# One block in place of two: key splitting and attention core of layers 2 and 3

## The chip, the cores and the metric

The kernel runs on one core of a Trainium2 chip. The metric is the device time of one execution in microseconds (us). Each engine runs its own instruction stream: PE multiplies matrices, DVE and ACT work on vectors, POOL does small vector work, and SP issues the DMA transfers. They order each other through semaphores.

## What is computed

The reference is a four-layer Perceiver. Each layer adds a cross attention, a self attention and a feed-forward stage to a state `x` of 256 rows and 256 columns. The change touches the cross attentions of layer 2 (softmax over all keys) and of layer 3 (softmax over the 32 largest scores of each row). Both project queries and keys with a bias; there are 16 heads of width 16, 256 queries and 4096 keys:

```python
def _L2_xattn_ref(queries, keys, values, Wq, bq, Wk, bk, Wv, bv, Wo, bo):
    ...
    q = (queries @ Wq + bq).reshape(B, L, N_HEADS, HEAD_DIM).transpose(0, 2, 1, 3)
    k = (keys @ Wk + bk).reshape(B, S, N_HEADS, HEAD_DIM).transpose(0, 2, 1, 3)
    ...
    scores = jnp.einsum('bhld,bhsd->bhls', q, k) * SCALE
    weights = jax.nn.softmax(scores, axis=-1)
    out = jnp.einsum('bhls,bhsd->bhld', weights, v)
    ...
def _L3_xattn_ref(x, knowledge_embeddings, Wq, bq, Wk, bk, Wv, bv, Wo, bo):
    ...
    scores = jnp.einsum('bhsd,bhnd->bhsn', Q, K) / SCALE
    topk_scores, topk_indices = jax.lax.top_k(scores, k)
    sparse_weights = jax.nn.softmax(topk_scores, axis=-1)
    ...
```

## The kernel before

The program is written as a row of blocks. In a block each engine has its own list of instructions; at the end of a block all engines meet, and none begins the next block before all have come. Inside a block they order each other with counters (semaphores that only rise) alone.

**The front.** A cross attention of layer 2 or 3 begins with a layer norm and then calls `biased_heads`, which calls `split_columns` (L1607): one block over 18 items, 2 of 256 columns for the queries and 16 of 512 columns for the keys. For an item PE makes the projection in one of PSUM banks 0 to 3 (L1688); ACT adds the bias and writes it as `full` in float32 (L1642) and as the first bfloat16 part (L1643); DVE makes the second and third part (L1654, L1655, L1656); SP stores the parts to DRAM, `query_parts` or `key_parts` (L1666). `full` and `part` are rings of 5, so ACT waits for the stores of the item 5 before. In between SP reads the split queries back into SBUF in stacked form (L1741), and late in the block the stacked keys of heads 0 and 1 (`EARLY = 2`, L1539). At the block's end SP waits until all stores and the queries have landed (L1677 and the line after it).

**The core.** Layer 2 goes on with `exponentials` (L1746), layer 3 with `largest` (L2348), each mostly one block. SP fetches the keys of heads 2 to 15 in a ring of 5 (layer 3: 4). PE first makes a lead of score tiles of 128 queries by 512 keys (`rows`, L1787 and L2404; a head has 16 tiles, and the lead is 22 tiles in layer 2 and 26 in layer 3) in two banks in turn, 4 and 5 in layer 2, 0 and 1 in layer 3. DVE takes the maximum of each tile (L1882) or its largest values (L2567); PE makes tile r only when DVE is done with tile r-2. Then come 128 steps. A step of layer 2 has the shifted scores of 4 key tiles (`shift`, L1811), the exponentials on ACT (L1859), the mixing with the values (`mix`, L1819) and two more score tiles; a step of layer 3 has besides the distances (L2425) with their penalties (L2487, L2442). `shift` of layer 2 writes banks 0 to 3. The first step needs the row maxima of head 0, which go from DVE over POOL and a transpose on PE back to DVE (`place`, L1892 and L2576).

```python
                def shift(i):
                    h, g = divmod(i, GROUPS)
                    if i == 0:
                        pe.wait_ge(*keys.ones_in())
```

The scratch tiles `full`, `left` and `part` of the front were given back before the core took its own (`pT`, `strips`, `cand` and others). After the core come short blocks (sum of the strips, division, output projection), then the rest of the layer. Values of layers 2 and 3 are made earlier, beside other blocks, so `values.share` is empty in these two layers. Layers 0 and 1 have another front (`norm_and_split`) in a block of its own.

Of the kernel before, what the change touches and what calls it, by code (L numbers as in the profile page):

```python
# [1606 lines left out]
def split_columns(core, jobs, values, queries, keys):  # L1607

    nc = core.nc
    items = [(emit, store, i, width, bias[:, i // (n // DT):i // (n // DT) + 1])
             for emit, store, n, width, bias in jobs for i in range(n)]
    RING = 5
    made, whole, rest = (core.counter(x) for x in ("made", "whole", "rest"))
    stored = [core.counter(f"part_stored{i}") for i in range(RING)]
    with core.scratch() as sb:
        full = sb("full", [P, RING, BANK])
        left = sb("left", [P, 2, BANK])
        part = sb("part", [P, PARTS, RING, BANK], BF16)  # L1620

        with core.block() as block:
            @block.tensor
            def _(pe):
                pe.wait_ge(*core.context_in)
                for i, (emit, _, j, _, _) in enumerate(items):
                    if i >= 4:
                        pe.wait_ge(*whole.reached(i - 3))
                    emit(j, core.bank[i % 4]).then_inc(*made.step())
                    for v in values.share(i, len(items)):  # L1630
                        values.make(pe, v, banks=(4, 5))

            @block.scalar
            def _(act):
                for i, (_, _, _, width, bias) in enumerate(items):
                    r = i % RING
                    act.wait_ge(*made.reached(i + 1))
                    if i >= RING:
                        act.wait_ge(*rest.reached(i - RING + 1))
                        act.wait_ge(*stored[r].reached(stores_by(i - RING, RING)))  # L1640
                    src = core.bank[i % 4][:, 0:width]
                    nc.scalar.activation(full[:, r, 0:width], src, ACT.Identity, bias=bias)  # L1642
                    nc.scalar.activation(part[:, 0, r, 0:width], src, ACT.Identity, bias=bias).then_inc(*whole.step())  # L1643
                    for v in values.share(i, len(items)):
                        values.keep(act, v, banks=(4, 5))

            @block.vector
            def _(dve):
                chain = Chain(dve, core.counter("dve_chain"))
                for i, (_, _, _, width, _) in enumerate(items):  # L1650
                    r = i % RING
                    dve.wait_ge(*whole.reached(i + 1))
                    l = left[:, i % 2, 0:width]
                    chain(nc.vector.tensor_tensor(l, full[:, r, 0:width], part[:, 0, r, 0:width], ALU.subtract))  # L1654
                    chain(nc.vector.tensor_copy(part[:, 1, r, 0:width], l))  # L1655
                    nc.vector.tensor_tensor(part[:, 2, r, 0:width], l, part[:, 1, r, 0:width], ALU.subtract).then_inc(*rest.step())  # L1656

            @block.sync
            def _(sp):
                keys.ones(sp)  # L1660
                landed = lambda i: stored[i % RING].reached(stores_by(i, RING))
                half = DT + (len(items) - DT) // DT
                for i, (_, store, j, width, _) in enumerate(items):
                    sp.wait_ge(*rest.reached(i + 1))
                    for dst, src in store(j, part[:, :, i % RING, 0:width]):
                        sp.dma_start(dst, src).then_inc(*stored[i % RING].step(16))  # L1666
                    if i == DT + 1:
                        for q in range(DT):
                            sp.wait_ge(*landed(q))
                        queries.fetch(sp)  # L1670
                    if i == half + 1:
                        for k in range(half - RING, half):
                            sp.wait_ge(*landed(k))
                    if i > half and keys.fetched < EARLY:
                        keys.fetch(sp)
# [70 lines left out]
def exponentials(core, oT, qs, keys, values, scale):  # L1746
# [13 lines left out]
    here = keys.fetched > 0  # L1760
    waiting = min(values.early + WAITING, ST)
    rest = ST - waiting
    with core.scratch() as sb:
# [4 lines left out]
        with core.block() as block:  # L1768
            @block.sync
# [10 lines left out]
            def _(pe):  # L1780
# [176 lines left out]
def cross(core, w, heads, scale, attention):  # L1957

    kd, qd = core.key_parts, core.query_parts
    with core.scratch() as sb:  # L1960
# [19 lines left out]
        with core.scratch() as sb2:  # L1980
# [6 lines left out]
            if heads is biased_heads:  # L1987
                keys = Keys(core, sb2("ks", [STACK + rows, ring, S], BF16), kd, ring)
                heads(core, store_k, store_q, w, values, queries, keys)
            else:  # L1990
# [901 lines left out]
```

## Time and profile before

| | |
|---|---|
| median of 3 runs | 2110.33 us (2107.04 to 2115.17) |
| the profiled execution | 2113.56 us, its span 2111.8 us |
| busy share of the span | PE 85%, DVE 61%, ACT 48%, PEld 49%, POOL 8% |
| mean granted PE clock | 0.905 |
| front of layer 2, from first to last work | 1043.7 to 1082.6 us |
| core block of layer 2 begins | 1088.7 us |
| front of layer 3, from first to last work | 1448.2 to 1489.5 us |
| core block of layer 3 begins | 1495.6 us |

Busy shares are means over stages that have different limits, so they don't tell what a piece of time is worth; the timeline around the two places and the waits do. PEld is the weight load of PE. SPq and PEq are an engine's sequencer: a wait for "PEq L105" is a wait at the end of a block.

### The profile page before, as it was taken

Reading aid. Unit: us, or ns where it says so; the run is one execution under the profiler, and the core shown is the slowest. Engines: PE = TensorE matmul, PEld = TensorE weight load, DVE = VectorE, ACT = ScalarE, POOL = GpSimd, SP = SyncE. Lnnn points to the kernel's source line nnn. Section 1 sums busy time; section 2 is a strip of 40 time slices with the busy share of each in tenths; the row PEclk is TensorE's granted clock in tenths of the full one; section 3 lists DMA queues with packets and bytes.
Section 4 is the critical chain, followed back from the end, with each engine's and each line's share of the span. In section 5 each row is a group of like instructions: output and inputs, shape, how many; then the busy total and the mean of one; then the engine's idle time right before and its main releaser. Section 6 shows DMA issues by size and latency. Waiting matters only on the chain. (4 is left out here: it accounts for less than half of the span.)

```text
span 2111.8 us, 32513 instructions
## 1 busy us (share of the span) xinstructions
PE 1795.3 (85%) x11841; PEld 1044.8 (49%) x11884; DVE 1281.5 (61%) x3407; ACT 1020.2 (48%) x1559; POOL 159.6 (8%) x478
## 2 busy tenths in 40 slices
PE   4669998987499987899979998788599999937499
PEld 3544444666144446688724444544144444414388
DVE  3958884657588843322378885335788888447300
ACT  2636665528366652111236665314177777805122
POOL 1410000001100000000000000000012212100000
PEclk9889999999599986799979999899599999958699
DMA  4352320002632201254173320544412121000332
GB/s 135 90 130 61 61 51 21 1 19 83 152 61 61 51 12 40 88 188 147 49 202 61 61 51 1 181 159 128 113 31 46 31 46 31 2 3 1 111 128 85
DMA packets 97398, 156.86 MB, mean 74 GB/s; under 512 B 18930, under 2 KB 80685, under 8 KB 90608
## 3 DMA queue, kind: packets, MB, share of 16 engines
q1 hardware_dynamic: 97232, 154.71, 27.5%
q8 instruction: 97, 1.59, 0.3%
q14 instruction: 69, 0.57, 0.1%
HBM read 127.18 MB, written 27.00 MB: 73 GB/s over the span
## 5 line engine op out<-in xcount | busy, mean ns | idle before, releaser
L2567 DVE MAX8 I-16942cand<-psum 128x8 f32<-128x128 f32 x1024 | 232.9, 290 | 48.3 <-PE psum L2404 44.5
L1882 DVE TENSOR_REDUCE I-1122pm<-psum 128x1 f32<-128x512 f32 x256 | 172.3, 691 | 39.2 <-PE psum L1787 36.2
L1882 DVE TENSOR_REDUCE I-6502pm<-psum 128x1 f32<-128x512 f32 x256 | 172.7, 691 | 38.0 <-PE psum L1787 34.2
L1882 DVE TENSOR_REDUCE I-12200pm<-psum 128x1 f32<-128x512 f32 x256 | 172.7, 691 | 30.2 <-PE psum L1787 26.4
L2487 ACT ACTIVATE I-16940penalty<-psum 128x1024 bf16<-128x1024 f32 x128 | 131.1, 1024 | 105.8 <-PE psum L2425 105.1
L1859 ACT ACTIVATE I-6500pT<-psum 128x1024 f32<-128x1024 f32 x128 | 131.1, 1024 | 87.3 <-PE psum L1811 86.9
L1859 ACT ACTIVATE I-12198pT<-psum 128x1024 f32<-128x1024 f32 x128 | 131.1, 1024 | 79.6 <-PE psum L1811 79.2
L1859 ACT ACTIVATE I-1120pT<-psum 128x1024 f32<-128x1024 f32 x128 | 131.0, 1024 | 62.6 <-PE psum L1811 62.1
L2494 ACT ACTIVATE I-16941p<-psum 128x1024 f32<-128x1024 f32 x128 | 130.3, 1018 | 2.3 <-PE psum L2442 2.0
L149 PE MATMUL psum<-wv,ctxT 128*128 128x256 f32 x384 | 109.6, 450 | 16.4 <-PEq L105 16.4
L1787 PE MATMUL psum<-I-6499ks,I-5813qs 96*128 96x512 bf16 x256 | 104.1, 409 | 22.1 <-DMA I-6499ks<-key_parts 20.1
L1787 PE MATMUL psum<-I-11868ks,I-11867qs 96*128 96x512 bf16 x256 | 104.1, 409 | 15.2 <-PEq L105 13.2
L2404 PE MATMUL psum<-I-16602ks,I-16600qs 96*128 96x512 bf16 x256 | 90.4, 410 | 22.2 <-PEq L105 13.3
L149 PEld LDWEIGHTS psum<-wv,ctxT 128*128 128x128 f32 x384 | 86.3, 230 | 37.5 <-issue 21.4
L1787 PE MATMUL psum<-I-1119ks,I-204qs 96*128 96x512 bf16 x256 | 97.6, 385 | 4.3 <-DVE I-1122pm L1882 4.1
L1819 PE MATMUL psum<-I-12198pT,vp 128*32 128x256 f32 x1024 | 82.4, 393 | 0.5 <-ACT I-12198pT L1859 0.5
L1819 PE MATMUL psum<-I-6500pT,vp 128*32 128x256 f32 x1024 | 82.3, 393 | 0.5 <-ACT I-6500pT L1859 0.5
L1819 PE MATMUL psum<-I-1120pT,vp 128*32 128x256 f32 x1024 | 81.8, 391 | 0.8 <-ACT I-1120pT L1859 0.8
L2450 PE MATMUL psum<-I-16941p,vp 128*32 128x256 f32 x1024 | 81.8, 391 | 0.5 <-ACT I-16941p L2494 0.5
L2425 PE MATMUL psum<-I-16601qt,I-16602ks 100*128 100x256 bf16 x512 | 78.6, 276 | 2.2 <-ACT I-16940penalty L2487 1.1
L2435 PE MATMUL psum<-I-16600qs,I-16602ks 99*128 99x256 bf16 x512 | 78.1, 275 | 0.7 <-ACT I-16941p L2494 0.5
L1811 PE MATMUL psum<-I-5813qs,I-6499ks 99*128 99x256 bf16 x512 | 78.6, 276 | 0.0
(645 smaller groups left out, 3194.7 us busy)
## 6 DMA issues: line engine op xcount, KB each, us to landing
I-15495up_w<-in_L_ffn_w SPq DMA_DIRECT2D x8, 1024.0 KB, 9.5
I-15496down_w<-in_L_ffn_w SPq DMA_DIRECT2D x8, 1024.0 KB, 8.6
I-29811up_w<-in_L_ffn_w SPq DMA_DIRECT2D x8, 1024.0 KB, 5.0
I-29812down_w<-in_L_ffn_w SPq DMA_DIRECT2D x8, 1024.0 KB, 7.6
I-10701up_w<-in_L_ffn_w1T SPq DMA_DIRECT2D x8, 896.0 KB, 4.7
I-10702gated_w<-in_L_ffn_w3T SPq DMA_DIRECT2D x8, 896.0 KB, 7.1
I-10703down_w<-in_L_ffn_w2T SPq DMA_DIRECT2D x8, 896.0 KB, 9.2
key_parts<-I-271part SPq DMA_DIRECT2D x16, 384.0 KB, 2.9
```

Source lines behind the costliest of these rows:

```text
L149: last = nc.tensor.matmul(bank[:, j * D:(j + 1) * D], self.core.ctxT[:, k, at:at + P], self.core.wv[:, k, :], start=k == 0, stop=k == DT - 1)
L1787: nc.tensor.matmul(core.bank[4 + r % 2], qs[0:STACK, h, t * P:(t + 1) * P], keys.of(h)[0:STACK, c * BANK:(c + 1) * BANK], start=True, stop ...
L1811: last = nc.tensor.matmul(core.bank[2 * (i % 2) + u // 2][:, (u % 2) * T:(u % 2 + 1) * T], keys.of(h)[:, k * P:(k + 1) * P], qs[:, h, :], ...
L1819: last = nc.tensor.matmul(core.bank[6 + h % 2][32 * u:32 * u + 32, 0:T], values.vp[:, g * QUAD + u, h * VW:h * VW + 32], pT[:, i % 2, u * ...
L1859: nc.scalar.activation(pT[:, i % 2, :].rearrange("p (a b) -> p a b", b=BANK), core.psum[:, 2 * (i % 2):2 * (i % 2) + 2, :], ACT.Exp, scale ...
L1882: nc.vector.tensor_reduce(pm[:, h % 2, t, c:c + 1], core.bank[4 + r % 2], AX.X, ALU.max).then_inc(*topped.step())
L2404: nc.tensor.matmul(core.bank[r % 2], qs[0:STACK, h, t * P:(t + 1) * P], keys.of(h)[0:STACK, c * BANK:(c + 1) * BANK], start=True, stop=Tru ...
L2425: last = nc.tensor.matmul(core.bank[2 + u // 2][:, (u % 2) * T:(u % 2 + 1) * T], keys.of(h)[:, k * P:(k + 1) * P], qt[:, h, :], start=True ...
L2450: last = nc.tensor.matmul(core.bank[6 + h % 2][32 * u:32 * u + 32, 0:T], vp[:, g * QUAD + u, h * VW:h * VW + 32], p[:, i % 2, u * T:(u + 1 ...
L2487: nc.scalar.activation(penalty[:, i % 2, :].rearrange("p (a b) -> p a b", b=BANK), core.psum[:, 2:4, :], ACT.Relu, scale=-HUGE).then_inc(* ...
L2494: nc.scalar.activation(p[:, i % 2, :].rearrange("p (a b) -> p a b", b=BANK), core.psum[:, 4:6, :], ACT.Exp, scale=scale).then_inc(*exped.s ...
L2567: last = nc.vector.max(ranks[:, c * IN_TILE + u, :], sets[:, u])
```

## The change

`split_columns` no longer opens a block. It allocates its tiles in the scratch that also holds the stacked keys, so they live until the end of the core, and returns a function `front(block)` and the counter value that ACT's last item reaches. `exponentials` and `largest` call `front(block)` first in their own block. Each engine's instructions of the front thus stand ahead of its instructions of the core in one block, and an engine goes from one to the other when its own are done. PE gets two waits: for the queries (before its first score tile), and for ACT's last item of the front (layer 2: before the first `shift`; layer 3: before its first score tile). SP's wait for the queries is gone; its wait for the stores stands, ahead of its fetch of head 2. The wait for the queries is also issued in layers 0 and 1.

```diff
-def split_columns(core, jobs, values, queries, keys):
+def split_columns(core, sb, jobs, queries, keys):
...
-    with core.scratch() as sb:
-        full = sb("full", [P, RING, BANK])
-        left = sb("left", [P, 2, BANK])
-        part = sb("part", [P, PARTS, RING, BANK], BF16)
-
-        with core.block() as block:
-            @block.tensor
...
-                    for v in values.share(i, len(items)):
-                        values.make(pe, v, banks=(4, 5))
...
-                for c in stored:
-                    sp.wait_ge(c.sem, c.count)
-                sp.wait_ge(*queries.all_in())
+    full = sb("full", [P, RING, BANK])
+    left = sb("left", [P, 2, BANK])
+    part = sb("part", [P, PARTS, RING, BANK], BF16)
+
+    def front(block):
+        @block.tensor
...
+            for c in stored:
+                sp.wait_ge(c.sem, c.count)
+
+    return front, whole.reached(len(items))
...
@@ exponentials
         with core.block() as block:
+            if front is not None:
+                front[0](block)
+
             @block.sync
...
                     if i == 0:
+                        if front is not None:
+                            pe.wait_ge(*front[1])
                         pe.wait_ge(*keys.ones_in())
...
+                pe.wait_ge(*queries.all_in())
                 for r in range(LEAD):
...
@@ cross
                 keys = Keys(core, sb2("ks", [STACK + rows, ring, S], BF16), kd, ring)
-                heads(core, store_k, store_q, w, values, queries, keys)
+                front = heads(core, sb2, store_k, store_q, w, queries, keys)
...
@@ largest
             with core.block() as block:
+                front[0](block)
+
                 @block.sync
...
+                    pe.wait_ge(*front[1])
+                    pe.wait_ge(*queries.all_in())
                     late = ST - values.early
                     for r in range(LEAD):
```

## Rows read from the trace of the kernel before

**Rows 1.** The page: the chain that ended last, by engine and line.
```profile
## 4 chain that ended last, share of the span: by engine, by line
PE 5%; DVE 0%; issue 0%
```

**Rows 2.** Timeline of layer 2's hand-over: start, duration, engine, line, out<-in, [idle <-releaser].
```profile
1047.27 28.23 PE L1688 MATMUL psum<-ctxT,area 128*128 128x512 f32 x64
...
1079.99 0.68 ACT L1643 ACTIVATE I-11871part<-psum,area 128x512 bf16<-128x512 f32 x1
...
1081.89 0.69 DVE L1656 TENSOR_TENSOR I-11871part<-I-11870left,I-11871part 128x512 bf16<-128x512 f32 x1
1088.65 1.28 ACT L1859 ACT_TABLE_LOAD   x1 [7.98 <-PEq L105]
...
1088.69 1.01 PE L1787 MATMUL psum<-I-11868ks,I-11867qs 96*128 96x512 bf16 x2 [13.19 <-PEq L105]
1089.32 11.04 DVE L1882 TENSOR_REDUCE I-12200pm<-psum 128x1 f32<-128x512 f32 x16 [6.73 <-PE psum L1787]
```

**Rows 3.** SP's wait for the stores (L1677), stretch 1085 to 1090 us.
```profile
L1677 SPq EVENT_SEMAPHORE  x1: 2731/2731/2731, 1085.4 to 1085.4; - x1
```

**Rows 4.** Fetch of the queries (L1741), layer 2, stretch 1043 to 1125 us.
```profile
L1741 SPq DMA_DIRECT2D I-11867qs<-query_parts x3: 588/601/608, 1055.4 to 1056.7; - x3
...
DMA to landing us min/median/max: 5.0/5.7/5.8
```

**Rows 5.** Key fetches (L1539) of heads 0, 1 and 2 in layer 2, with landing times.
```profile
L1539 SPq DMA_DIRECT2D I-11868ks<-key_parts x3: 482/580/582, 1070.9 to 1072.0; - x3
...
DMA to landing us min/median/max: 5.6/5.9/6.2
...
L1539 SPq DMA_DIRECT2D I-11868ks<-key_parts x3: 571/601/615, 1073.2 to 1074.5; - x3
...
DMA to landing us min/median/max: 8.2/8.4/8.8
...
L1539 SPq DMA_DIRECT2D I-11868ks<-key_parts x3: 323/576/1701, 1088.7 to 1089.7; - x3
...
DMA to landing us min/median/max: 4.5/5.2/6.7
```

**Rows 6.** Busy time and granted clock (PEclk) by stretch, layer 2.
```profile
core 0: us, PE busy (x) PEld busy (x) DVE busy (x) ACT busy (x) POOL busy (x), PEclk, DMA share, GB/s
1088.70:1103.70 15.00, 12.99 (x25) 2.31 (x26) 13.46 (x23) 1.24 (x1) 0.77 (x4) 0.50 0.81 158
1103.70:1110.30 6.60, 6.60 (x34) 2.52 (x33) 4.39 (x7) 3.04 (x3) 0.00 (x0) 0.53 0.00 0
1110.30:1200.00 89.70, 89.70 (x808) 38.01 (x804) 79.08 (x128) 59.26 (x65) 5.41 (x28) 1.00 0.32 63
...
1078.00:1079.00 1.00, 0.00 (x0) 0.00 (x0) 0.97 (x2) 0.00 (x0) 0.00 (x0) 1.00 1.27 288
1079.00:1080.00 1.00, 0.00 (x0) 0.00 (x0) 0.09 (x1) 0.59 (x2) 0.00 (x0) 0.60 1.13 172
```

**Rows 7.** Timeline, layer 2: lead's end, first steps, head 2's first tile (1114.07).
```profile
1103.25 0.28 DVE L1892 COPY I-11867qs<-psum 3x256 bf16<-3x256 bf16 x1
...
1103.68 1.06 PE L1811 MATMUL psum<-I-11867qs,I-11868ks 99*128 99x256 bf16 x4
...
1105.38 1.06 PE L1811 MATMUL psum<-I-11867qs,I-11868ks 99*128 99x256 bf16 x4
...
1108.21 1.06 PE L1811 MATMUL psum<-I-11867qs,I-11868ks 99*128 99x256 bf16 x4
...
1110.54 0.60 PE L1811 MATMUL psum<-I-11867qs,I-11868ks 99*128 99x256 bf16 x4
...
1112.09 0.60 PE L1811 MATMUL psum<-I-11867qs,I-11868ks 99*128 99x256 bf16 x4
...
1114.07 0.38 PE L1787 MATMUL psum<-I-11868ks,I-11867qs 96*128 96x512 bf16 x1
```

**Rows 8.** Timeline of layer 3's hand-over.
```profile
1472.03 10.38 PE L1688 MATMUL psum<-ctxT,area 128*128 128x512 f32 x20 [2.90 <-ACT I-16605part L1643]
...
1486.90 0.68 ACT L1643 ACTIVATE I-16605part<-psum,area 128x512 bf16<-128x512 f32 x1
...
1488.79 0.69 DVE L1656 TENSOR_TENSOR I-16605part<-I-16604left,I-16605part 128x512 bf16<-128x512 f32 x1
...
1495.67 1.01 PE L2404 MATMUL psum<-I-16602ks,I-16600qs 96*128 96x512 bf16 x2 [13.26 <-PEq L105]
...
1496.29 3.90 DVE L2567 MAX8 I-16942cand<-psum 128x8 f32<-128x128 f32 x19 [6.80 <-PE psum L2404]
```

**Rows 9.** Key fetches of head 0 (1478.2) and heads 2, 3 (1495.6), layer 3.
```profile
L1539 SPq DMA_DIRECT2D I-16602ks<-key_parts x3: 473/571/580, 1478.2 to 1479.3; - x3
...
DMA to landing us min/median/max: 5.0/5.9/6.2
...
L1539 SPq DMA_DIRECT2D I-16602ks<-key_parts x6: 320/572/973, 1495.6 to 1498.7; - x6
...
DMA to landing us min/median/max: 4.8/6.2/7.5
```

**Rows 10.** Timeline of PE, layer 3: first steps by their L2435 row.
```profile
1524.29 1.06 PE L2435 MATMUL psum<-I-16600qs,I-16602ks 99*128 99x256 bf16 x4
...
1527.95 1.04 PE L2435 MATMUL psum<-I-16600qs,I-16602ks 99*128 99x256 bf16 x4
...
1531.22 0.60 PE L2435 MATMUL psum<-I-16600qs,I-16602ks 99*128 99x256 bf16 x4
...
1533.64 0.60 PE L2435 MATMUL psum<-I-16600qs,I-16602ks 99*128 99x256 bf16 x4
```

**Rows 11.** Timeline: layer norm's last work before layer 2's front, and the front's first.
```profile
1043.06 0.37 ACT L318 COPY xnT<-psum 128x256 f32<-128x256 f32 x1 [2.18 <-PE psum L308]
...
1043.73 3.75 PE L1688 MATMUL psum<-xnT,area 128*128 128x256 f32 x8 [0.70 <-PEq L105]
```

**Rows 12.** DMA issues: the transfer of the kernel that lands fastest, us to landing.
```profile
out<-x SPq DMA_DIRECT2D x1, 256.0 KB, 2.1
```

More of the change, by code:

```diff
@@ L1616, in split_columns @@
     stored = [core.counter(f"part_stored{i}") for i in range(RING)]
-    with core.scratch() as sb:
-        full = sb("full", [P, RING, BANK])
-        left = sb("left", [P, 2, BANK])
-        part = sb("part", [P, PARTS, RING, BANK], BF16)
-        with core.block() as block:
-            @block.tensor
[L1624 to L1629, printed above, removed]
-                    for v in values.share(i, len(items)):
-                        values.make(pe, v, banks=(4, 5))
[L1633 to L1675, printed above, removed]
-                for c in stored:
-                    sp.wait_ge(c.sem, c.count)
-                sp.wait_ge(*queries.all_in())
@@ new lines, in split_columns, with _ @@
+    full = sb("full", [P, RING, BANK])
[3 more added lines that the diff above has]
+        @block.tensor
+        def _(pe):
+            pe.wait_ge(*core.context_in)
+            for i, (emit, _, j, _, _) in enumerate(items):
+                if i >= 4:
+                    pe.wait_ge(*whole.reached(i - 3))
+                emit(j, core.bank[i % 4]).then_inc(*made.step())
+        @block.scalar
+        def _(act):
+            for i, (_, _, _, width, bias) in enumerate(items):
+                r = i % RING
+                act.wait_ge(*made.reached(i + 1))
+                if i >= RING:
+                    act.wait_ge(*rest.reached(i - RING + 1))
+                    act.wait_ge(*stored[r].reached(stores_by(i - RING, RING)))
+                src = core.bank[i % 4][:, 0:width]
+                nc.scalar.activation(full[:, r, 0:width], src, ACT.Identity, bias=bias)
+                nc.scalar.activation(part[:, 0, r, 0:width], src, ACT.Identity, bias=bias).then_inc(*whole.step())
+        @block.vector
+        def _(dve):
+            chain = Chain(dve, core.counter("dve_chain"))
+            for i, (_, _, _, width, _) in enumerate(items):
+                r = i % RING
+                dve.wait_ge(*whole.reached(i + 1))
+                l = left[:, i % 2, 0:width]
+                chain(nc.vector.tensor_tensor(l, full[:, r, 0:width], part[:, 0, r, 0:width], ALU.subtract))
+                chain(nc.vector.tensor_copy(part[:, 1, r, 0:width], l))
+                nc.vector.tensor_tensor(part[:, 2, r, 0:width], l, part[:, 1, r, 0:width], ALU.subtract).then_inc(*rest.step())
+        @block.sync
+        def _(sp):
+            keys.ones(sp)
+            landed = lambda i: stored[i % RING].reached(stores_by(i, RING))
+            half = DT + (len(items) - DT) // DT
+            for i, (_, store, j, width, _) in enumerate(items):
+                sp.wait_ge(*rest.reached(i + 1))
+                for dst, src in store(j, part[:, :, i % RING, 0:width]):
+                    sp.dma_start(dst, src).then_inc(*stored[i % RING].step(16))
+                if i == DT + 1:
+                    for q in range(DT):
+                        sp.wait_ge(*landed(q))
+                    queries.fetch(sp)
+                if i == half + 1:
+                    for k in range(half - RING, half):
+                        sp.wait_ge(*landed(k))
+                if i > half and keys.fetched < EARLY:
+                    keys.fetch(sp)
+            for c in stored:
+                sp.wait_ge(c.sem, c.count)
@@ L1743, in stack_queries, with exponentials @@
         row += times * HD
-def exponentials(core, oT, qs, keys, values, scale):
+def exponentials(core, oT, qs, queries, keys, values, scale, front=None):
     nc = core.nc
@@ L1993, in cross @@
             if attention is largest:
-                redo = largest(core, oT, qs, qt, keys, values, scale)
+                redo = largest(core, oT, qs, qt, queries, keys, values, scale, front)
             else:
-                exponentials(core, oT, qs, keys, values, scale)
+                exponentials(core, oT, qs, queries, keys, values, scale, front)
         if attention is largest:
@@ L2345, with largest @@
 ROWS_T = ROWS_M + 1
-def largest(core, oT, qs, qt, keys, values, scale):
+def largest(core, oT, qs, qt, queries, keys, values, scale, front):
     nc = core.nc
```

8 lines of the change are left out of this document (4 added, 4 removed).

## The prediction

> **What bounds the kernel now.** The shares of busy time on the page say little here, and its chain of waits stops within the last stage [rows 1]. So I read the timeline around the place where each front ends and its core begins, then the waits of SP there, then the table of stretches with the granted clock.
>
> In layer 2, PE ends its last projection at 1047.27 + 28.23 = 1075.50 us, ACT its last part at 1080.67 and DVE its last at 1081.89 + 0.69 = 1082.58; then nothing computes until PE starts at 1088.69 and DVE at 1089.32 [rows 2]. SP is what all wait for: it stands in its wait for the last stores until 1085.4 + 2.73 = 1088.1 [rows 3], and the meeting of the engines takes the other 0.5 us. DVE needs none of these stores: its first core tile needs a score tile, which needs the queries, fetched from 1055.4 on and landed within 5.8 us of each issue [rows 4], and the keys of head 0, whose last piece was issued at 1072.0 and landed at most 6.2 us later, at 1078.2 [rows 5]. Once begun, the lead is bound by DVE: 16 tiles in 11.04 us, 0.69 each without a gap [rows 2], while PE at half its clock still keeps up [rows 6]. DVE goes on so until it places the maxima of head 0 at 1103.25, and PE's first shifted scores follow at 1103.68 [rows 7]. From there PE is busy without a gap [rows 6]. So the start of the dense part hangs on when DVE begins its lead, and DVE begins it after a store that it doesn't need.
>
> Layer 3 repeats the pattern: PE ends at 1482.41, ACT at 1487.58, DVE at 1489.48, PE starts again at 1495.67 and DVE at 1496.29 [rows 8].
>
> **The change, part by part.** *DVE's hand-over, layer 2.* After the change DVE goes from its last item (1082.58) straight to tile 0. PE has that tile ready if the keys are there: 1078.2, plus 1089.32 - 1088.69 = 0.63 us for a first score tile, is 1078.8 [rows 2, 5], 3.7 us ahead of DVE. DVE's start moves from 1089.32 to about 1082.6: 6.7 us. Without this cover (keys landing as late as those of head 1, 8.8 us after issue [rows 5]) tile 0 would be there at 1081.4, still in time.
>
> *DVE's hand-over, layer 3.* Here PE waits for ACT's last item ahead of its first score tile, since the lead uses banks 0 and 1; queued behind that wait are all score tiles, and DVE waits for them. It opens at 1487.58, and tile 0 is there 1496.29 - 1495.67 = 0.62 us later, at 1488.2; DVE is free at 1489.48 [rows 8], so the wait hides behind DVE with 1.3 us to spare. The keys of head 0 landed at 1479.3 + 6.2 = 1485.5 at the latest [rows 9]. DVE's start moves from 1496.29 to 1489.5: 6.8 us.
>
> *What is late next.* SP keeps its wait for the stores, and the fetch of head 2 is queued behind it, as the block's end was before: it starts at 1088.1 in place of 1088.66. In layer 2 the keys of head 2 were there by 1089.7 + 6.7 = 1096.4 [rows 5] and first used at 1114.07 [rows 7]; with use 6.7 us earlier, 1107.4, 11 us are left. In layer 3 heads 2 and 3 are there by 1498.7 + 7.5 = 1506.2 [rows 9], ahead of even the first step at 1524.29 - 6.8 = 1517.5 [rows 10]. In layer 2 PE's new wait for ACT's last item stands before the first shift (then at about 1097), 16 us after ACT is done, and its wait for the queries has long been open; both cost nothing. In layers 0 and 1 the added wait is for transfers that have landed. ACT's load of the exponential table, 1.28 us [rows 2], comes directly after its last part and ends by 1082, 15 us or so before the first exponential; if it were placed in front of that exponential instead, it would cost 1.28 us once.
>
> *The branch from front to core* on DVE, if there is one, has no row of its own. Below nothing it can't be. The nearest row, a whole meeting of the engines with its branch, took 1043.73 - 1043.43 = 0.3 us [rows 11]; the far end is a stall for code, below. I take nothing for it, since the 0.3 us hold the meeting as well, and keep 0.3 per layer for the range.
>
> *The clock.* In layer 2 it fell between 1079 and 1080, when PE had stopped at 1075.5 [rows 2, 6]. It was at the lower level (1.2 GHz, 0.50) through the lead and for 6.3 us of dense work after it, until about 1110. The first three steps took 1110.54 - 1103.68 = 6.86 us, the next 1112.09 - 1110.54 = 1.55 [rows 7], so the low level costs 6.86 - 3 x 1.55 = 2.2 us. In layer 3 steps at the low level took 3.66 and 3.27 us against 2.42 [rows 10]: 1.24 + 0.85 = 2.1 us. After the change PE works for a moment at 1078.2 and then pauses until DVE's first maximum is done, at 1082.6 + 0.69 = 1083.3: 4.5 us in place of one pause of 13.2. In layer 3 it pauses from 1482.41 to 1487.6. I take the clock to fall and rise as before, relative to the dense work: nothing, with -2.2 and -2.1 us as one end and as much more lost as the other.
>
> *Sum.* 6.7 + 6.8 = 13.5 us. Nothing after the cores waits on anything that doesn't move along: each later block begins when the engines meet. The profiled execution took 2113.56 us (span 2111.8 and 1.8 around it), which gives 2100.1; it was 3.2 us above the median of the runs, 2110.33, so the median becomes 2096.8 us.
>
> **The rivals.** *(A) Straight hand-over, clock as before:* 13.5 us, 2096.8. Chance 0.60.
>
> *(B) The clock helps.* If PE's short work at 1078.2 keeps it at the upper level (2.4 GHz), the first steps of layer 2 run at 1.55 us, and an early rise does the same in layer 3: up to 2.2 + 2.1 more, so 13.5 + 4.3 = 17.8 us, 2092.5. For it speaks that PE's pauses are shorter, 2.7 and 4.5 us in place of 13.2; against it, that the lead kept PE busy 12.99 of 15.00 us [rows 6] at the low level without a rise. Chance 0.12.
>
> *(C) A stall for code.* DVE enters the core's code at once, where 6.7 us of waiting used to cover its loading. If the core's first instructions were only then fetched, it would take at least what the fastest transfer of the kernel took, 2.1 us [rows 12], in each layer: 13.5 - 4.2 = 9.3 us, 2101.0. Against it speak the 0.3 us of a normal block change [rows 11], with no room for such a fetch. Chance 0.15. The Trainium skill (Runtime: NRT & Kernel Launch, "Instruction fetch mechanics") states that a taken branch to a target outside the prefetched pages forces a fetch before execution goes on; by that rule this rival would hold, and the row of the block change doesn't show it.
>
> *(D) It doesn't do what it says.* If DVE's two parts were still separated by a meeting, or the core's first tile waited for something that lands with the last store, nothing moves: 2110.3. Against it: the diff leaves no wait between DVE's last item and its first tile but the score tile. Chance 0.08.
>
> *(E) Slower, by the clock.* The lead comes sooner after PE's pause, and the dense part starts earlier in whatever state the clock is. If the rise then comes later in the dense work, each step at the low level costs in layer 2 about (6.86 / 3) - 1.55 = 0.7 us and in layer 3 about 1.0. The gain of 13.5 us is eaten after some 16 such steps over both layers (0.85 each), and slower by 0.5% (10.6 us) needs 24.1 / 0.85 = 28 of them, against the 5 of now; at 28 the time is 2121. Against it: in both layers the rise came in the third step of dense work. Chance 0.05. The Trainium skill (TensorE: Matmul & The Clock Gate, "A second HAM failure mode: psum-queue depth-cycling") describes a kernel in which small pauses between groups of matmuls let the clock go back and forth; that rule would favour (E). In the lead of this trace the clock stood still at 0.50, and in the steps at 1.00.
>
> **How the numbers follow.** The likeliest case gives 2096.8. Its own ends are 0.6 us for two branches, 1.3 for a table load out of place, 4.3 either way for the clock, and some 3 for the median of few runs (those of before lie 8 us apart). Range: below, it takes in (B) at 2092.5 with 3 us of scatter, 2089.5; above, (C) at 2101.0 with 4 us, 2105. (D) and (E) are left out, with what of the others lies at the edges: 0.2 at most. A measurement of this kernel tells about 0.5% from no change, 10.6 us, so faster means below 2099.8. (A) lies 3.0 us inside that and falls there in about 8 of 10 (0.48), (B) always (0.12), (C) in 3 of 10 (0.05): 0.65. Slower: most of (E) and a sliver of (D), 0.05. The rest, 0.30, is no change that can be told.
>
> **What would show it.** Right: DVE's idle time before its first core tile is below 0.1 us in both layers, and the tile starts within 0.3 us of DVE's last part; PE's first score tile of layer 2 starts near 1078, with DVE still in the front; the first shifted scores come at about 1097 (1103.68 - 6.7) and the first distances of layer 3 6.8 us earlier relative to its front; SP's fetch of head 2 starts at the same time as before. (B) and (E) show in the granted clock of the first steps, (C) as idle DVE with a tile ready, (D) as a wait at a block's end. The prediction would be wrong if DVE's lead ran slower than 0.69 us a tile with the stores still in flight, or if something after the cores were tied to a transfer that doesn't come earlier with them.

## The result, and the profile after

The kernel after takes 2092.4 us (median of 4 runs, 2090.38 to 2093.09), the one before 2109.53 us in the same comparison (4 runs): a ratio of 0.992, 95% interval 0.9902 to 0.9937, or 17.1 us less. The forecast was 13.5 us less, 2096.8 us. A second comparison gave 2095.55 us (5 runs) against 2109.96 (17 runs), ratio 0.9931 (0.9918 to 0.9944), 14.4 us less. The profiled execution took 2092.85 us, its span 2091.0.

To see where the time went, I cut both traces at the first statistics of each layer norm, the same instruction in every stage. Timeline of DVE at the four norms that enclose the cross attentions of layers 2 and 3, in the trace before (start, duration, engine, line, out<-in):

```profile
1039.41 0.75 DVE L287 BATCH_NORM_STATS2 I-11810stats<-x 128x6 f32<-128x256 f32 x2 [0.70 <-PEq L105]
...
1323.03 0.75 DVE L287 BATCH_NORM_STATS2 I-15502stats<-x 128x6 f32<-128x256 f32 x2 [0.70 <-PEq L105]
...
1443.40 0.75 DVE L287 BATCH_NORM_STATS2 I-16530stats<-x 128x6 f32<-128x256 f32 x2 [0.68 <-PEq L105]
...
1882.87 0.75 DVE L287 BATCH_NORM_STATS2 I-28553stats<-x 128x6 f32<-128x256 f32 x2 [0.69 <-PEq L105]
```

and in the trace after:

```profile
1034.62 0.75 DVE L287 BATCH_NORM_STATS2 I-11812stats<-x 128x6 f32<-128x256 f32 x2 [0.70 <-PEq L105]
...
1310.87 0.75 DVE L287 BATCH_NORM_STATS2 I-15489stats<-x 128x6 f32<-128x256 f32 x2 [0.70 <-PEq L105]
...
1431.64 0.75 DVE L287 BATCH_NORM_STATS2 I-16517stats<-x 128x6 f32<-128x256 f32 x2 [0.68 <-PEq L105]
...
1864.03 0.75 DVE L287 BATCH_NORM_STATS2 I-28525stats<-x 128x6 f32<-128x256 f32 x2 [0.69 <-PEq L105]
```

The stage of layer 2 went from 283.62 to 276.25 us, that of layer 3 from 439.47 to 432.39: 14.45 us of the 20.8 us between the spans. The other 6.3 us lie in stages whose work is the same in both kernels (layer 2's norm, ahead of anything that the change moves, comes 4.8 us earlier already; the only thing that the change adds up to there is PE's wait for the queries). The experiments come back to them.

The timeline after of layer 2's hand-over answers to [rows 2, 7]:

```profile
1072.91 0.59 PE L1784 MATMUL psum<-I-11870ks,I-11869qs 96*128 96x512 bf16 x2 [2.46 <-DMA I-11870ks<-key_parts]
1074.63 0.68 ACT L1639 ACTIVATE I-11873part<-psum,area 128x512 bf16<-128x512 f32 x1
1075.33 1.28 ACT L1859 ACT_TABLE_LOAD   x1
1076.53 0.69 DVE L1650 TENSOR_TENSOR I-11873part<-I-11872left,I-11873part 128x512 bf16<-128x512 f32 x1
1077.14 11.04 DVE L1882 TENSOR_REDUCE I-11876pm<-psum 128x1 f32<-128x512 f32 x16
...
1091.06 0.28 DVE L1892 COPY I-11869qs<-psum 3x256 bf16<-3x256 bf16 x1
1091.49 1.06 PE L1810 MATMUL psum<-I-11869qs,I-11870ks 99*128 99x256 bf16 x4
...
1098.38 0.60 PE L1810 MATMUL psum<-I-11869qs,I-11870ks 99*128 99x256 bf16 x4
```

PE makes the first two score tiles while DVE still splits the last item; DVE's first maximum begins as its last part ends (1076.53 + 0.69 = 1077.22), where 6.73 us of idle time stood; the table load follows ACT's last part. Against the end of DVE's front the first shift comes 14.27 us later, where it was 1103.68 - 1082.58 = 21.10: 6.83 us gained. SP's wait for the stores went on alone. Its row after (count of waits, shortest, median and longest in ns, first and last start) answers to [rows 3]; the second line, from the timeline, is SP's fetch of the next keys behind it:

```profile
L1671 SPq EVENT_SEMAPHORE  x2: 28/2404/4780, 1078.9 to 1083.8; - x2
...
1083.99 4.93 SPq L1539 DMA_DIRECT2D I-11870ks<-key_parts  x9
```

Busy time and clock by stretch answer to [rows 6] (the same columns):

```profile
1077.90:1091.40 13.50, 11.85 (x22) 2.12 (x22) 12.58 (x22) 0.00 (x0) 0.77 (x4) 0.50 0.81 196
1091.40:1097.60 6.20, 6.20 (x30) 2.54 (x33) 3.98 (x7) 2.53 (x3) 0.00 (x0) 0.50 1.01 182
1097.60:1190.00 92.40, 92.40 (x834) 38.87 (x830) 81.58 (x131) 61.41 (x66) 5.41 (x28) 1.00 0.30 61
```

The lead and 6.2 us of dense work ran at the lower level, as before (6.3 to 6.6), and PE has no gap from the first step on, though the keys of the next heads are now fetched while it works (DMA share 1.01, before 0.00). Layer 3's hand-over answers to [rows 8]:

```profile
1475.33 0.68 ACT L1639 ACTIVATE I-16592part<-psum,area 128x512 bf16<-128x512 f32 x1
1476.07 0.61 PE L2407 MATMUL psum<-I-16589ks,I-16587qs 96*128 96x512 bf16 x2 [3.80 <-ACT I-16592part L1639]
1477.24 0.69 DVE L1650 TENSOR_TENSOR I-16592part<-I-16591left,I-16592part 128x512 bf16<-128x512 f32 x1
1477.85 6.90 DVE L2572 MAX8 I-16600cand<-psum 128x8 f32<-128x128 f32 x34
...
1502.85 1.06 PE L2428 MATMUL psum<-I-16588qt,I-16589ks 100*128 100x256 bf16 x4
```

The last of these rows is the first distances. Their row before is

```profile
1521.28 1.06 PE L2425 MATMUL psum<-I-16601qt,I-16602ks 100*128 100x256 bf16 x4
```

Measured from the end of DVE's front (1477.24 + 0.69 = 1477.93 after, 1489.48 before) they come 24.92 us later in place of 31.80.

### The profile page after: what moved, and what is told of

Same layout as the page of the kernel before. It is cut to its first block and busy times, and to the rows that moved or that the text cites. A ratio compares the mean times of both kernels' runs of the same rounds, so it can differ in the third digit from the quotient of the medians.

```text
span 2091.0 us, 32536 instructions
## 1 busy us (share of the span) xinstructions
PE 1792.4 (86%) x11884; PEld 1041.9 (50%) x11884; DVE 1281.4 (61%) x3407; ACT 1020.2 (49%) x1559; POOL 159.5 (8%) x478
## 5 line engine op out<-in xcount | busy, mean ns | idle before, releaser
L2572 DVE MAX8 I-16600cand<-psum 128x8 f32<-128x128 f32 x1024 | 232.9, 290 | 41.2 <-PE psum L2407 37.4
L1882 DVE TENSOR_REDUCE I-6503pm<-psum 128x1 f32<-128x512 f32 x256 | 172.7, 691 | 36.2 <-PE psum L1784 32.4
L1882 DVE TENSOR_REDUCE I-11876pm<-psum 128x1 f32<-128x512 f32 x256 | 172.8, 691 | 23.5 <-PE psum L1784 19.7
L2492 ACT ACTIVATE I-16598penalty<-psum 128x1024 bf16<-128x1024 f32 x128 | 131.1, 1025 | 99.0 <-PE psum L2428 98.2
L1859 ACT ACTIVATE I-6501pT<-psum 128x1024 f32<-128x1024 f32 x128 | 131.1, 1024 | 85.4 <-PE psum L1810 85.0
L1859 ACT ACTIVATE I-11874pT<-psum 128x1024 f32<-128x1024 f32 x128 | 131.1, 1024 | 80.8 <-PE psum L1810 80.4
L2499 ACT ACTIVATE I-16599p<-psum 128x1024 f32<-128x1024 f32 x128 | 130.3, 1018 | 2.1 <-PE psum L2445 1.8
L1784 PE MATMUL psum<-I-6500ks,I-5814qs 96*128 96x512 bf16 x256 | 103.6, 407 | 21.4 <-DMA I-6500ks<-key_parts 19.3
L1784 PE MATMUL psum<-I-11870ks,I-11869qs 96*128 96x512 bf16 x256 | 103.7, 407 | 8.5 <-DVE I-11876pm L1882 6.0
L2407 PE MATMUL psum<-I-16589ks,I-16587qs 96*128 96x512 bf16 x256 | 90.0, 409 | 14.3 <-DVE I-16600cand L2572 9.5
```

Source lines behind the costliest of these rows:

```text
L1784: nc.tensor.matmul(core.bank[4 + r % 2], qs[0:STACK, h, t * P:(t + 1) * P], keys.of(h)[0:STACK, c * BANK:(c + 1) * BANK], start=True, stop ...
L1859: nc.scalar.activation(pT[:, i % 2, :].rearrange("p (a b) -> p a b", b=BANK), core.psum[:, 2 * (i % 2):2 * (i % 2) + 2, :], ACT.Exp, scale ...
L1882: nc.vector.tensor_reduce(pm[:, h % 2, t, c:c + 1], core.bank[4 + r % 2], AX.X, ALU.max).then_inc(*topped.step())
L2407: nc.tensor.matmul(core.bank[r % 2], qs[0:STACK, h, t * P:(t + 1) * P], keys.of(h)[0:STACK, c * BANK:(c + 1) * BANK], start=True, stop=Tru ...
L2492: nc.scalar.activation(penalty[:, i % 2, :].rearrange("p (a b) -> p a b", b=BANK), core.psum[:, 2:4, :], ACT.Relu, scale=-HUGE).then_inc(* ...
L2499: nc.scalar.activation(p[:, i % 2, :].rearrange("p (a b) -> p a b", b=BANK), core.psum[:, 4:6, :], ACT.Exp, scale=scale).then_inc(*exped.s ...
```

## Experiments

"Stages" below are the two stretches between norms, taken in each kernel's trace as above. Where a layer is not merged, three traces (before, the single-layer kernel and the one with the wait for the queries alone) give 283.62, 283.09 and 283.42 us for layer 2 and 439.47, 439.36 and 439.27 for layer 3; that is 283.4 and 439.4, within 0.3 us. The rest of the span is not so steady: in the 13 traces besides that of before it took between 1378.9 and 1388.7 us, whatever the kernel; in that of before 1388.7, in that of after 1382.4.

### Each layer alone

```diff
-                front = heads(core, sb2, store_k, store_q, w, queries, keys)
+                front = heads(core, sb2, store_k, store_q, w, queries, keys, values, attention is largest)
```

The last argument makes the front a block of its own, as before: in layer 3 for the first kernel, in layer 2 (`attention is exponentials`) for the second.

> Layer 2's front and core in one block, layer 3's in two as before. Theory (DVE's straight hand-over pays, layer by layer): layer 2's cross attention (from its layer norm to that of the next stage) is 6 to 8 us shorter than the 283.6 us of before, layer 3's stays within 2 us of 439.5, ratio about 0.9967, time some 7 us below before. Rival (part of the gain comes from something both layers' merging shares, such as the placing of the code or of the tiles): layers 0 and 1, which lose 5.6 us between the two traces already, are shorter here too, and the time falls by 10 us or more.

> Layer 3's front and core in one block, layer 2's in two as before. Theory: layer 3's cross attention is 6 to 8 us shorter than the 439.5 us of before, layer 2's stays within 2 us of 283.6, ratio about 0.9967. The two halves add up to the gain of the whole change, 13.5 to 17 us. Rival (shared cause): this one and the other half together gain clearly less or clearly more than the whole.

Layer 2 alone: 2101.84 us, ratio 0.9965 (0.9952 to 0.9978). Layer 3 alone: 2102.18 us, 0.9966 (0.9953 to 0.9978); both against 2108.97 us. The stage of the merged layer took 276.60 and 432.70 us, 6.8 and 6.7 below the unmerged 283.4 and 439.4. DVE at the start of layer 3's lead, with layer 2 merged alone:

```profile
1481.93 6.90 DVE L2651 MAX8 I-16929cand<-psum 128x8 f32<-128x128 f32 x34 [6.76 <-PE psum L2485]
```

and with layer 3 merged alone:

```profile
1483.59 6.89 DVE L2651 MAX8 I-16616cand<-psum 128x8 f32<-128x128 f32 x34
```

The 6.76 us of idle time is there in the one and gone in the other, and each layer brings its share by itself. The two medians lie 7.1 and 6.8 us below the one of before, which adds up to 13.9.

### The added wait for the queries alone

```diff
+                pe.wait_ge(*queries.all_in())
                 for r in range(LEAD):
```

> The kernel before, with PE's added wait for the queries in layers 0 to 2 and nothing else of the change. Theory: the wait is for transfers that have long landed; time as before within 0.15% (3 us), the first six stages as long as before within the scatter. Rival (the 5.6 us that the changed kernel's trace gains ahead of layer 2 come from this wait or from the shifted code): the time is 4 to 6 us below before, and the stages of layer 1 are shorter by 2.8 us each.

2108.3 us (11 runs), ratio 0.9997 (0.9988 to 1.0006): nothing, as costed. This trace also shows one thing that moves the rest of the span. The feed-forward stage of layer 0, whose own work is the same in all kernels, took 31.99 us in the trace of before and 29.36 here. The added wait in the cross attention ahead of it is not the reason: the trace of after has the same wait, and 31.85 us. Stretch, length, busy times and clock, first of before:

```profile
439.66:471.65 31.99, 27.23 (x113) 20.93 (x113) 21.81 (x34) 8.88 (x15) 0.00 (x0) 0.89 0.09 25
```

then of this kernel:

```profile
441.63:470.99 29.36, 24.60 (x113) 19.77 (x113) 21.81 (x34) 8.87 (x15) 0.00 (x0) 0.99 0.10 28
```

The same 113 matmuls took 27.23 us of PE at a granted clock of 0.89 and 24.60 at 0.99. Other stages have such pairs of lengths: layer 1's self attention took 79.98 us before and 76.27 here, its cross attention 316.56 and 313.23, its feed-forward 171.22 before and 168.46 after.

### Straight hand-over, or no wait for the stores?

Two kernels split the gain. The first keeps two blocks, but moves SP's wait for the stores into the core's block; the second keeps one block, but has DVE wait for the stores.

```diff
-    return front, whole.reached(len(items))
+    with core.block() as block:
+        front(block)
+    return [(c.sem, c.count) for c in stored]
...
             @block.sync
             def _(sp):
+                for c in front or ():
+                    sp.wait_ge(*c)
```

```diff
+                if front is not None:
+                    for c in front[2]:
+                        dve.wait_ge(c.sem, c.count)
                 for r in range(TILES):
```

> The changed kernel with a meeting of the engines put back between front and core, but without the stores in it: SP waits for them in the core's block, ahead of head 2. Theory (most of the gain is the wait for the last stores, the rest the meeting and PE's first tile): per layer the core's first DVE tile comes about 1.5 to 2 us after DVE's last part (end of SP's last issue, 0.3 us of meeting, 0.63 us of score tile), so 5 us of the 6.7 us are kept: time 10 us below before, 3.4 us above the changed kernel. Rival (the meeting itself is the cost): all but 1 us per layer is lost again, time within 2 us of before.

> The changed kernel, one block, but DVE waits for all stores of the front before its first core tile, in both layers. It takes away the one thing that the theory says pays and leaves the merging of the streams, the placing of the tiles and PE's early first tiles. Theory: the first core tile comes when the last store has landed, some 5.6 us after DVE's last part; the two stages lose 5.5 us each, so of the 13.8 us some 2.8 remain (the meeting, and the 0.63 us of a score tile that is ready): time 2107. Rival (the meeting or the placing of the tiles pays): at least half of the gain remains, 2103 or less.

Two blocks without the stores' wait: 2093.57 us, ratio 0.9929 (0.9916 to 0.9943), stages 277.70 and 434.70. One block with it: 2105.42 us (12 runs), ratio 0.9977 (0.9966 to 0.9989), stages 282.91 and 438.35. DVE at the start of the two leads, in the first:

```profile
1077.65 11.04 DVE L1879 TENSOR_REDUCE I-12196pm<-psum 128x1 f32<-128x512 f32 x16 [2.00 <-PE psum L1783]
...
1477.81 6.90 DVE L2568 MAX8 I-16938cand<-psum 128x8 f32<-128x128 f32 x34 [2.01 <-PE psum L2404]
```

and in the second:

```profile
1080.49 11.04 DVE L1882 TENSOR_REDUCE I-11876pm<-psum 128x1 f32<-128x512 f32 x16 [6.50 <-DMA key_parts<-I-11873part]
...
1487.13 6.91 DVE L2575 MAX8 I-16605cand<-psum 128x8 f32<-128x128 f32 x34 [6.08 <-DMA key_parts<-I-16597part]
```

In the stages the full change gains 283.4 - 276.4 = 7.0 and 439.4 - 432.5 = 6.9, 13.9 us in all (the mean of three traces of a merged layer each). Of these the first kernel keeps 5.7 + 4.7 = 10.4 us, the second 0.5 + 1.0 = 1.5. So about three quarters of the gain come from dropping the wait for the stores, which the lead doesn't need, even with the meeting in place. The other 3.5 us need the meeting gone as well: with it DVE is idle for 2.0 us per layer, since PE makes its first tile only after all have come (in the stages 1.3 and 2.2 us). The two shares don't simply add up: of those 3.5 us the single block gives only 1.5 while DVE waits for the stores. The medians of both kernels are some 5 us (first) and 4 us (second) better than these stages; the rest of their spans took 1379.2 and 1378.9 us, the shortest of all. By the medians the first kernel can't be told from the full change (0.9929 and 0.9931), so the meeting's share rests on the stages of the traces alone.

### The next wait: the ring of the stores

ACT waits for slots in the ring. Longest waits of the two fronts after (engine, tile, line <- releaser: us in total, times, longest):

```profile
ACT I-11871full L1638 <- DMA key_parts<-I-11873part: 5.8, 2, 4.0
...
ACT I-16590full L1638 <- DMA key_parts<-I-16592part: 10.2, 2, 7.4
```

A ring of 7 for the parts and of 2 for `full`, which only DVE reads, takes the same room as 5 and 5 (25600 bytes of each partition):

```diff
-    RING = 5
+    RING, FULL = 7, 2
...
+                if i >= FULL:
+                    act.wait_ge(*rest.reached(i - FULL + 1))
                 if i >= RING:
-                    act.wait_ge(*rest.reached(i - RING + 1))
                     act.wait_ge(*stored[r].reached(stores_by(i - RING, RING)))
```

I made it on the kernel after and on the kernel before, and ran the kernel after again beside them.

> The changed kernel once more, beside runs of before on the same chip. Its two merged stages are 6.9 and 6.8 us shorter than in the kernels that don't merge them, 13.8 us in all, while its median lay 17.1 below before. Theory (the rest is the scatter of stages the change doesn't touch): ratio near 1 - 13.8 / 2109 = 0.9935, within 0.0008. Rival (the whole change has a further gain of 3 us or so outside the two stages): ratio near 0.992 again, and the untouched stages shorter than in the halves.

> The changed kernel with 7 slots for the parts in place of 5, and 2 for the full values in place of 5 (there is no room for more of both). Theory (after the merging, the stores hold DVE up only through the ring of slots: ACT waited 7.35 us for a slot in layer 3's front, 2 and 4 us in layer 2's, and DVE then had nothing): DVE's idle time in the front nearly vanishes; its first core tile comes 4 to 6 us earlier in layer 3, where the keys of head 0 are next late, and 2 to 2.5 us in layer 2: 6 to 8 us below the changed kernel. Rival (the DMA queue is the bound, the ring only shows it): the stores and with them head 0's keys land later by what DVE gains, under 2 us in all.

> The same ring sizes in the kernel before. Theory: there the core begins when the last store has landed, and the stores pass through the DMA queue at its own pace, so a DVE that is done earlier gains little: 0 to 3 us in both layers together, clearly less than the ring gives the changed kernel. Rival (the ring is worth as much without the merging): both kernels gain the same, 6 us or more.

On the kernel after: 2083.69 us, ratio 0.9884 (0.9868 to 0.99); in a later comparison 2086.15 us, 0.9889 (0.9874 to 0.9904). Stages 273.4 and 427.8 (mean of both traces): 3.0 and 4.7 us less than without. On the kernel before: 2103.79 us (12 runs), 0.9976 (0.9964 to 0.9988), stages 281.88 and 436.22: 1.5 and 3.2 us less. The larger ring is worth 7.7 us with the hand-over and 4.7 without it. I had expected 0 to 3 us there, so that expectation missed, though the ring is worth less without the hand-over, as expected: DVE is done sooner, but then waits longer at the boundary. DVE in layer 2, the larger ring on the kernel before:

```profile
1072.60 0.69 DVE L1657 TENSOR_TENSOR I-11871part<-I-11870left,I-11871part 128x512 bf16<-128x512 f32 x1
1081.79 11.04 DVE L1883 TENSOR_REDUCE I-12205pm<-psum 128x1 f32<-128x512 f32 x16 [8.50 <-PE psum L1788]
```

and on the kernel after, with PE's and DVE's rows in layer 3:

```profile
1074.04 11.04 DVE L1883 TENSOR_REDUCE I-11876pm<-psum 128x1 f32<-128x512 f32 x16
...
1467.36 1.01 PE L2408 MATMUL psum<-I-16594ks,I-16592qs 96*128 96x512 bf16 x2 [5.63 <-DMA I-16594ks<-key_parts]
...
1468.20 0.69 DVE L1651 TENSOR_TENSOR I-16597part<-I-16596left,I-16597part 128x512 bf16<-128x512 f32 x1
1468.81 6.90 DVE L2573 MAX8 I-16605cand<-psum 128x8 f32<-128x128 f32 x34
```

8.50 us of idle time in place of 6.73 in the one, none in the other. In layer 3 the keys of head 0 are now what PE's first tile waits for. That tile is ready at about 1467.36 + 0.62 = 1468.0, still 0.9 us ahead of DVE (1468.20 + 0.69 = 1468.89), so these keys don't cost anything yet. They would be the next limit if DVE got earlier by more than that; no run tries it.

### The clock

Rival (B) raises the question whether the lower level could be avoided. The first try adds one matmul of 256 columns, whose result nobody reads, after each score tile of the lead but the first. In layer 2 PE's wait for ACT's last item moves ahead of the lead with it, since the added matmul writes a bank of the front.

```diff
+                    if front is not None and r >= 1:
+                        nc.tensor.matmul(core.bank[2][:, 0:T], qs[0:STACK, 0, 0:P], keys.of(0)[0:STACK, 0:T], start=True, stop=True)
```

> The changed kernel with one more matmul of 256 columns behind each score tile of the lead but the first, into a bank that nothing reads before it is written again (21 in layer 2, 25 in layer 3): PE is busier while DVE sets the pace. It prices the clock term of the prediction. Theory: PE's clock rises during the lead, the first steps take 1.55 us in layer 2 and 2.42 in layer 3, gain 2.2 + 2.1 = 4.3 us in the two stages. Rival: the clock stays at 0.50 in the lead all the same, or the extra matmuls delay the score tiles: no gain, or up to 2 us lost.

2097.87 us, ratio 0.9938 (0.9923 to 0.9953); stages 276.75 and 432.83, no gain. Stretches of layer 2, columns as in [rows 6]:

```profile
1080.00:1093.90 13.90, 13.88 (x42) 2.99 (x41) 13.25 (x22) 0.00 (x0) 0.77 (x4) 0.50 0.82 197
1093.90:1099.00 5.10, 5.10 (x25) 2.23 (x23) 3.02 (x6) 2.05 (x2) 0.00 (x0) 0.50 1.03 180
```

PE was busy 13.88 of 13.90 us, and the clock stood at the lower level all the same. Once down, it was not brought back by this. So the next kernels keep PE busy from the end of its projections on, with float32 matmuls ahead of the lead and after its first two tiles, and one bfloat16 matmul of 512 columns after each further tile, on the larger ring: first in both layers, then in layer 2 alone with fewer of the float32 ones. The cut shows the first kernel's layer 2; `fill(n, bank, ...)` issues n matmuls that nobody reads, `wide` stands for float32 operands and `thin()` for bfloat16 ones. The ring without them ran a second time beside the first of them.

```diff
+                if front is not None:
+                    fill(4, 7, wide, BANK)
+                    pe.wait_ge(*front[1])
                 pe.wait_ge(*queries.all_in())
...
                     rows(r)
+                    if front is not None and r == 1:
+                        fill(6, 7, wide, BANK)
+                    if front is not None and r >= 2:
+                        fill(1, 2, thin(), BANK)
```

> The kernel with 7 slots, and extra matmuls that keep PE busy from the end of its front to the end of the lead: 10 (layer 2) and 15 (layer 3) in float32 of 512 columns before and after the first two score tiles, then one of 512 columns behind each score tile. The earlier try, with the clock already down, kept PE busy 13.88 of 13.90 us at 0.50 without a rise; this one never lets it fall. Theory (a PE that comes to the lead at full clock keeps it, as in layer 0, 1.00 with 11.85 of 16.00 us busy): the clock stays at 1.00 through the lead, the first steps take 1.55 and 2.42 us, 4.3 us less than with 7 slots alone. Rival (the lead pulls the clock down whatever comes before): the clock falls, a score tile with its extra matmul then takes PE some 0.85 us against DVE's 0.69 and 0.80, and 2 to 5 us are lost.

> The kernel with 7 slots once more, beside the one that holds the clock. It was 0.9884 of before; its two stages 273.4 and 427.6 us. Expected: ratio 0.9884 to 0.990 (the two stages alone give 1 - 21.6 / 2109 = 0.9898), the stages within 0.5 us of the last time. Rival: its first result was a lucky draw on untouched stages and the ratio comes back above 0.990.

> The kernel with 7 slots, with extra matmuls in layer 2 alone, and fewer: 2 in float32 behind PE's front, 3 more behind the first two score tiles, then one in bfloat16 behind each score tile of the lead. The earlier try held the clock at 1.00 through layer 2's lead, but its 10 took 8.9 us and DVE's third tile came 3.1 us late; in layer 3 the clock fell within the lead all the same. Theory (what the low clock costs in the first steps is given back if it never falls and DVE isn't delayed): layer 2's cross attention takes 273.4 - 2.2 = 271.2 us, layer 3's 427.8 as with 7 slots. Rival (the extra matmuls delay the score tiles by as much): 273 to 274 us again.

Both layers: 2093.05 us, ratio 0.9923 (0.9906 to 0.9941), which is worse than the ring alone (2086.15 in the same comparison); stages 273.8 and 433.5 us in place of 273.4 and 427.8. I had taken half the price of a float32 matmul of 512 columns: they took about 0.9 us each, so they made the third tile late. PE's first group of them and DVE's wait in layer 2:

```profile
1068.89 3.60 PE L1826 MATMUL psum<-ctxT 128*128 128x512 f32 x8
...
1078.33 8.46 DVE L1894 TENSOR_REDUCE I-11876pm<-psum 128x1 f32<-128x512 f32 x14 [3.78 <-PE psum L1785]
```

The count is of halves, 8 for 4 matmuls. In layer 3 the clock fell within the lead, although it had been held at 1.00 up to there. Stretches of layer 3:

```profile
1476.00:1485.00 9.00, 6.55 (x22) 1.31 (x21) 7.90 (x42) 0.00 (x0) 0.00 (x0) 1.00 0.76 181
1486.00:1497.00 11.00, 9.06 (x20) 1.38 (x18) 10.38 (x55) 0.00 (x0) 1.79 (x9) 0.50 0.16 33
```

PE was idle a quarter of the time there, in short pauses behind DVE, and the clock went from 1.00 to 0.50. The Trainium skill (TensorE: Matmul & The Clock Gate, "A second HAM failure mode: psum-queue depth-cycling") describes a kernel in which small pauses between groups of matmuls let the clock go back and forth between its two levels. The two rows agree with it as far as the fall goes; they show one fall, not a going back and forth.

Layer 2 alone, with 2 and 3 of the float32 matmuls in place of 4 and 6: 2084.63 us, ratio 0.9876 (0.9857 to 0.9895), the fastest ratio of all, though its interval and those of the ring alone overlap. The stage of layer 2 took 269.95 us in place of 273.4, 3.4 less. Stretches, then DVE and PE:

```profile
1071.00:1077.00 6.00, 5.59 (x15) 2.23 (x14) 5.79 (x11) 3.81 (x5) 0.00 (x0) 1.00 1.00 229
1077.00:1089.00 12.00, 11.59 (x43) 2.42 (x42) 11.84 (x22) 0.00 (x0) 0.77 (x4) 1.00 0.77 220
```

```profile
1076.21 9.80 DVE L1893 TENSOR_REDUCE I-11876pm<-psum 128x1 f32<-128x512 f32 x16
...
1089.11 0.60 PE L1809 MATMUL psum<-I-11869qs,I-11870ks 99*128 99x256 bf16 x4
...
1093.62 0.60 PE L1809 MATMUL psum<-I-11869qs,I-11870ks 99*128 99x256 bf16 x4
```

The same first and fourth step with the larger ring alone, whose lead began at 1074.04:

```profile
1088.40 1.06 PE L1811 MATMUL psum<-I-11869qs,I-11870ks 99*128 99x256 bf16 x4
...
1094.86 0.60 PE L1811 MATMUL psum<-I-11869qs,I-11870ks 99*128 99x256 bf16 x4
```

At 1.00 the 16 tiles took 9.80 us, not 11.04. The first shift came 12.90 us after DVE's start, where it takes 14.36 with the ring alone, and the first three steps took 4.51 us in place of 6.46: 1.46 + 1.95 = 3.4 us, the whole gain of the stage. The added matmuls are not what made the lead faster: with those of the first try, at 0.50, 16 tiles took 11.08 us. A PE at the upper level made it faster.

## Why the prediction came out as it did

**DVE's hand-over, 6.7 + 6.8 us.** Right. DVE's idle time is gone in both layers; the first shift of layer 2 came 6.83 us sooner after the front, and the first distances of layer 3 came 6.88 us sooner after theirs (24.92 in place of 31.80). In the stages it is 7.0 and 6.9 us, 13.9 in all, against the forecast 13.5.

**The covers.** PE's first two tiles of layer 2 were ready by 1073.5, 3.6 us ahead of DVE (forecast 3.7 for the first). In layer 3 PE's wait for ACT's last item opened at 1476.0, and the tiles were there by 1476.7, 1.2 us ahead of DVE (forecast 1.3). The table load sits behind ACT's last part. The wait for the queries costs nothing by its own run. SP's fetch of head 2 began at 1083.99, 6.8 us after DVE's front. I had it at 5.5 (1088.1 - 1082.6): the stores landed 1.3 us later than that, and the slack of 11 us took it up.

**The rivals.** (C), a stall for code: DVE's first core tile starts within its last part of the front, so there is no room for one. The Trainium skill (Runtime: NRT & Kernel Launch, "Instruction fetch mechanics") has a taken branch to a target outside the prefetched pages wait for a fetch. Here no such wait is to be seen on DVE; whether it takes such a branch between front and core at all, no row tells. (D): the idle time is gone, and one layer at a time gives half each. (E): the clock rose after 6.2 us of dense work in layer 2, as before, and layer 3's first steps took 3.66 and 3.03 us (before 3.66 and 3.27). (B) did not come either: the first three steps of layer 2 took 1098.38 - 1091.49 = 6.89 us (before 6.86). The 17.1 us of the first comparison look like (B)'s 17.8, but the traces give (B) nothing; a second comparison gave 14.4, and 13.9 lies within the intervals of both (13.3 to 20.7 us by the first, 11.8 to 17.3 by the second).

**The term for few runs.** I corrected the profiled execution by 3.2 us and allowed 3 for scatter. That its trace held a long version of the untouched stages, 1388.7 us where other traces have as little as 1378.9, is why the two spans differ by 20.8 and not by 14. In the clearest pair the clock differs (0.89 and 0.99 in layer 0's feed-forward); why it does between executions, no run tells. Nor is it settled why the medians of the two kernels that divide the gain come out some us better than their stages.

**The step that failed** is "once begun, the lead is bound by DVE ... while PE at half its clock still keeps up". It had no weight in the sum, since the clock stayed as it was, but it sized (B). PE and DVE take turns over two banks: a pace of 0.69 us a tile without any gap on DVE looked like DVE's own limit, and with PE at 1.00 it was 9.80 / 16 = 0.61. A single maximum lasted 0.68 us by its record in both (medians 684 and 680 ns, in the kernel after and here), but at 1.00 each begins before the one ahead of it has ended. With the clock held, layer 2's stage became 3.4 us shorter, not the 2.2 forecast for the first steps: 1.46 us of it is the lead, 1.95 the first steps. So the low level costs more than forecast in layer 2, and what avoided it was PE kept busy from the front on. In layer 3 the clock was never held through the lead, so its 2.1 us are not tested.

## What to carry to other kernels

Before merging two stages, look for the engine whose lead the rest waits for, and ask which of the things that it waits for at the boundary it needs: here, by the stages, three quarters of the gain were a wait for stores that only a later fetch needs, and one quarter came from dropping the meeting on top of it. Then ask what such a merge makes worth more: the larger ring gave 4.7 us ahead of a boundary and 7.7 without one, and change and ring together (0.9884) beat both kernels. And compare kernels stage by stage: from trace to trace the untouched stages took between 1378.9 and 1388.7 us, and that is about half a per cent of the whole time.

## What was not expected of the hardware

- PE busy for 13.88 of 13.90 us with score tiles and added matmuls did not bring the clock up from 0.50, while in the kernel after it rose after 6.2 us of the dense steps.
- DVE's row without a gap was no proof that DVE sets the pace: the maxima of 128x512 from PSUM followed each other at 0.69 us a tile with PE at 0.50 and at 0.61 with PE at 1.00.
- A float32 matmul of 512 columns took about 0.9 us at 1.00 (two records of 0.45 us). The front's own projections show the same price: 28.23 us for 64 records [rows 2].
